# Loading the weights of six stages one stage ahead, into buffers that lie apart

## What was changed

Six stages get (part of) their loads one stage early: l0s during l0a, l0f during l0s, l1f during l1s, the query weight alone of l2a during l1f, l2f during l2x, and l3x during l3s. A class `Ahead` holds the buffers, one semaphore and the list of loads; the buffers are taken ahead of the stage that issues the loads, on a chosen side of SBUF, so that they share no bytes with it. The loads are issued by SyncE, in most stages behind the stage's own loads. The stage that uses them waits for all loads of its group at once; l3x moves the wait for its output weight to SyncE. The arithmetic stays as it is.

```diff
+class Ahead:
+    def __init__(self, core, name, side):
+        self.nc, self.name, self.side, self.ctx = core.nc, name, side, ExitStack()
+        self.loaded = core.nc.alloc_semaphore(f"{name}_loaded_ahead")
+        self.tensors, self.loads = {}, []
+        core.ahead[name] = self
+
+    def add(self, name, shape, src):
+        self.tensors[name] = self.ctx.enter_context(self.nc.sbuf_tensor(f"{self.name}_{name}", shape, F32, side=self.side))
+        self.loads.append((self.tensors[name], src))
+
+    def issue(self):
+        for dst, src in self.loads:
+            self.nc.sync.dma_start(dst[:], src).then_inc(self.loaded, 16)
+
+    def wait(self, engine):
+        engine.wait_ge(self.loaded, 16 * len(self.loads))
...
+def bit_ffn_ahead(core, layer, side):
+    ahead, name, dram = Ahead(core, f"l{layer}f", side), f"l{layer}f", core.dram
+    ahead.add("lanes", [16, D * 1024 // 16], dram[f"{name}_lanes"])
+    ahead.add("w1", [P, DC, 2048], chunked(dram[f"{name}_w1"], 2048))
+    ahead.add("w2", [P, 8, D], chunked(dram[f"{name}_w2"], D))
...
 def small_head_attention(core, layer):
...
+    early, following = core.ahead.pop(name, None), None
+    if layer in (0, 1):
+        following = bit_ffn_ahead(core, layer, "left")
+    if layer == 3:
+        following = quantised_ahead(core, "right")
+    with Stage(core, name, early) as st:
...
                 if projected:
                     sp.dma_start(wo[:], chunked(dram[f"{name}_wo"], D)).then_inc(wo_loaded, 16)
+                if following:
+                    following.issue()
...
 def bit_ffn(core, layer):
...
-                sp.dma_start(lanes[:], dram[f"{name}_lanes"]).then_inc(lanes_loaded, 16)
-                for dst, src in loads:
-                    sp.dma_start(dst, src).then_inc(loaded, 16)
+                if following:
+                    following.issue()
+                early.wait(sp)
...
-                act.wait_ge(lanes_loaded, 16)
+                early.wait(act)
...
 def rotary_attention(core):
...
-                sp.dma_start(wq[:], chunked(dram["L2_attn_Wq"], H * HD)).then_inc(wq_loaded, 16)
                 for dst, src in ((cosT, "l2a_cosT"), (sinT, "l2a_sinT"), (mask, "causal_add_64"), (keep, "causal_mul_64")):
...
-                            pe.wait_ge(wq_loaded, 16)
+                            early.wait(pe)
```

More of the change, by code:

```diff
@@ L51, in __init__ @@
         self.lower, self.upper = psum[:, 0, :], psum[:, 1, :]
+        self.ahead = {}
 class Stage:
-    def __init__(self, core, name):
-        self.core, self.nc, self.name = core, core.nc, name
+    def __init__(self, core, name, early=None):
+        self.core, self.nc, self.name, self.early = core, core.nc, name, early
     def __enter__(self):
@@ L66, in __exit__ @@
         self.ctx.close()
+        if self.early:
+            self.early.ctx.close()
+            self.sems.append(self.early.loaded)
         if kind is None:
@@ L126, in pool, with small_head_ahead, query_weight_ahead, mixed_ffn_ahead @@
                                      ).then_inc(self.rstd_ready, 1)
+def small_head_ahead(core, layer, side):
+    ahead, name = Ahead(core, f"l{layer}s", side), f"l{layer}s"
+    for n in ("wq", "wk", "wv"):
+        ahead.add(n, [P, DC, D], chunked(core.dram[f"{name}_{n}"], D))
+    ahead.add("ctxT", [P, DC, TOK], chunked(core.dram["ctxT"], TOK))
+    return ahead
+def bit_ffn_ahead(core, layer, side):
[3 more added lines that the diff above has]
+    ahead.add("w2", [P, 8, D], chunked(dram[f"{name}_w2"], D))
+    if layer == 1:
+        ahead.add("had", [P, DC, D], chunked(dram["hadamard"], D))
+    else:
+        ahead.add("w_norm", [P, D], dram["L0_ffn_w_norm"].partition_broadcast(P))
+    return ahead
+def query_weight_ahead(core, name, src, side):
+    ahead = Ahead(core, name, side)
+    ahead.add("wq", [P, DC, 2048], chunked(core.dram[src], 2048))
+    return ahead
+def mixed_ffn_ahead(core, side):
+    ahead, dram = Ahead(core, "l2f", side), core.dram
+    ahead.add("w1", [P, DC, D], chunked(dram["L2_ffn_W1"], D))
+    ahead.add("w2", [P, DC, 8], chunked(dram["L2_ffn_W2"], 8))
+    ahead.add("b1", [P, D], dram["L2_ffn_b1"].partition_broadcast(P))
+    ahead.add("b2", [P, 8], dram["L2_ffn_b2"].partition_broadcast(P))
+    ahead.add("vw", [P, DC, 512], chunked(dram["l2f_v"], 512))
+    ahead.add("uw", [P, 4, D], chunked(dram["l2f_u"], D))
+    return ahead
+def quantised_ahead(core, side):
+    ahead, dram = Ahead(core, "l3x", side), core.dram
+    ahead.add("wq", [P, DC, D], chunked(dram["L3_xattn_Wq"], D))
+    ahead.add("wkv", [P, DC, 2 * D], chunked(dram["L3_xattn_Wkv"], 2 * D))
+    ahead.add("bq", [P, D], dram["L3_xattn_bq"].partition_broadcast(P))
+    ahead.add("bkv", [P, 2 * D], dram["L3_xattn_bkv"].partition_broadcast(P))
+    ahead.add("ctxT", [P, DC, TOK], chunked(dram["ctxT"], TOK))
+    return ahead
 def load_start(core):
@@ L211, in latent_attention @@
     HALVES = (LOWER, UPPER)
+    following = small_head_ahead(core, 0, "right")
     with Stage(core, "l0a") as st:
@@ L559, in rotary_attention @@
     HALVES = (LOWER, UPPER)
-    with Stage(core, "l2a") as st:
-        wq, wk, wv = (st.sb(n, [P, DC, H * HD]) for n in ("wq", "wk", "wv"))
+    early = core.ahead.pop("l2a")
+    with Stage(core, "l2a", early) as st:
+        wq = early.tensors["wq"]
+        wk, wv = (st.sb(n, [P, DC, H * HD]) for n in ("wk", "wv"))
         wo = st.sb("wo", [P, H, D])
@@ L572, in rotary_attention @@
         norm = Norm(st)
-        (wq_loaded, wk_loaded, wv_loaded, wo_loaded, tables_loaded, xc_ready, xT_made, xT_ready) = st.signals(
-            "wq_loaded wk_loaded wv_loaded wo_loaded tables_loaded xc_ready xT_made xT_ready")
+        (wk_loaded, wv_loaded, wo_loaded, tables_loaded, xc_ready, xT_made, xT_ready) = st.signals(
+            "wk_loaded wv_loaded wo_loaded tables_loaded xc_ready xT_made xT_ready")
         (q_made, q_scaled, q_swapped, q_ready, k_made, k_scaled, k_swapped, k_ready, v_made, v_ready) = st.signals(
@@ L858, in small_head_attention @@
     name = f"l{layer}s"
-    with Stage(core, name) as st:
-        wq, wk, wv = (st.sb(n, [P, DC, D]) for n in ("wq", "wk", "wv"))
+    early, following = core.ahead.pop(name, None), None
[4 more added lines that the diff above has]
+    with Stage(core, name, early) as st:
+        wq, wk, wv = (early.tensors[n] if early else st.sb(n, [P, DC, D]) for n in ("wq", "wk", "wv"))
         own = st.sb("own", [P, HC])
-        front_loads = [(w[:], chunked(dram[f"{name}_{n}"], D)) for w, n in ((wq, "wq"), (wk, "wk"), (wv, "wv"))]
+        front_loads = [(w[:], chunked(dram[f"{name}_{n}"], D)) for w, n in ((wq, "wq"), (wk, "wk"), (wv, "wv")) if not early]
         tables = [(own[:], dram[f"own_head_{HD}"])]
         if cross:
-            ctxT, cT = st.sb("ctxT", [P, DC, TOK]), st.sb("cT", [P, DC, P])
+            ctxT, cT = early.tensors["ctxT"] if early else st.sb("ctxT", [P, DC, TOK]), st.sb("cT", [P, DC, P])
         else:
@@ L917, in _ @@
                     sp.dma_start(dst, src).then_inc(front_loaded, 16)
-                if cross:
+                if cross and not early:
                     sp.dma_start(ctxT[:], chunked(dram["ctxT"], TOK)).then_inc(ctx_loaded, 16)
@@ L954, in turn_probs @@
                     last.then_inc(pT_made, 1)
-                pe.wait_ge(front_loaded, 16 * len(front_loads))
+                if early:
+                    early.wait(pe)
+                else:
+                    pe.wait_ge(front_loaded, 16 * len(front_loads))
                 def turn_input(f):
@@ L1131, in copy_context @@
                     nc.gpsimd.tensor_copy(cT[:], ctxT[:, :, bass.ts(t, P)]).then_inc(cT_ready, 1)
-                if cross:
+                if early:
+                    early.wait(pool)
+                elif cross:
                     pool.wait_ge(ctx_loaded, 16)
@@ L1260, in _ @@
                 pipelined_by_three(dve, turn)
+QUERIES_AHEAD = {1: ("l2a", "L2_attn_Wq")}
 def bit_ffn(core, layer):
@@ L1281, in bit_ffn @@
     NB = len(blocks) + 1
-    with Stage(core, name) as st:
-        w1, w2 = st.sb("w1", [P, DC, 2 * HID]), st.sb("w2", [P, HC, D])
+    early, following = core.ahead.pop(name), None
+    if layer in QUERIES_AHEAD:
+        following = query_weight_ahead(core, *QUERIES_AHEAD[layer], "right")
+    with Stage(core, name, early) as st:
+        w1, w2, lanes = (early.tensors[n] for n in ("w1", "w2", "lanes"))
         t1, t2 = st.sb("t1", [P, DC, 2 * HID], BF16), st.sb("t2", [P, HC, D], BF16)
-        lanes = st.sb("lanes", [LANES, D * HID // LANES])
         by_lanes = 0 if rotated else NB - 1
@@ L1291, in bit_ffn @@
         ones = st.sb("ones", [P, P])
-        loads = [(w1[:], chunked(dram[f"{name}_w1"], 2 * HID)), (w2[:], chunked(dram[f"{name}_w2"], D))]
         if rotated:
-            had = st.sb("had", [P, DC, D])
-            loads.append((had[:], chunked(dram["hadamard"], D)))
+            had = early.tensors["had"]
```

(45 more changed lines are left out.)

## What the kernel has to compute

```python
x = _layernorm(x + _L0_attn_ref(x, L0_attn_Wq_down, ...), axis=-1)
x = _layernorm(x + _L0_xattn_ref(x, ctx_2048, L0_xattn_Wq, L0_xattn_Wk, L0_xattn_Wv), axis=-1)
x = _layernorm(x + _L0_ffn_ref(x, L0_ffn_w_norm, L0_ffn_w_gv, L0_ffn_w_out), axis=-1)
x = _layernorm(x + _L1_attn_ref(x, L1_attn_Wq, ...), axis=-1)
x = _layernorm(x + _L1_xattn_ref(x, ctx_2048, ...), axis=-1)
x = _layernorm(x + _L1_ffn_ref(x, L1_ffn_w_gate, L1_ffn_w_up, L1_ffn_w_down), axis=-1)
x = _layernorm(x + _L2_attn_ref(x, L2_attn_Wq, L2_attn_Wk, L2_attn_Wv, L2_attn_Wo), axis=-1)
x = _layernorm(x + _L2_xattn_ref(x, ctx_2048, ctx_2048, ...), axis=-1)
x = _layernorm(x + _L2_ffn_ref(x, L2_ffn_U, L2_ffn_V, L2_ffn_W1, L2_ffn_b1, L2_ffn_W2, L2_ffn_b2), axis=-1)
x = _layernorm(x + _L3_attn_ref(x, L3_attn_w_project, L3_attn_w_out), axis=-1)
x = _layernorm(x + _L3_xattn_ref(x, ctx_2048, L3_xattn_Wq, L3_xattn_bq, L3_xattn_Wkv, L3_xattn_bkv, ...), axis=-1)
x = _layernorm(x + _L3_ffn_ref(x, L3_ffn_router_w, ...), axis=-1)
```

```python
scale = jnp.clip(jnp.mean(jnp.abs(w)), EPS)
q = jnp.clip(jnp.round(w / scale), -1.0, 1.0) * scale
```

## The kernel as it stood

| what | value |
|---|---|
| median of 3 executions | 5533.56 us |
| the profiled execution | 5528.96 us, span 5527.2 us |
| TensorE matmul, VectorE, ScalarE, GpSimd busy | 79%, 63%, 39%, 12% of the span |
| DMA | 36 GB/s in the mean |

### One profiled run, no edit

One profiled execution on the slowest core, in us unless ns is written; L12 is line 12 of the kernel. 1 busy time (PEld: TensorE's weight loads), 2 busy tenths in 40 slices (PEclk: granted clock), 3 DMA queues, 4 the chain that ended last, 5 costly groups with the idle time before them and its releaser, 6 DMA issues. The chain is left out here.

```text
span 5527.2 us, 75382 instructions
## 1 busy us (share of the span) xinstructions
PE 4368.6 (79%) x27362; PEld 2746.5 (50%) x27362; DVE 3499.7 (63%) x5797; ACT 2128.4 (39%) x3545; POOL 662.1 (12%) x731
## 2 busy tenths in 40 slices
PE   8967634799999976545699986775588888799998
PEld 5645511466666655433588874453222222355554
DVE  6957767566666646578676664466889889622222
ACT  5645432232333222222244431232588888611110
POOL 3420000222223221000000001001000000000000
PEclk9988855999999988777799998997655555599999
DMA  1000010200000000100100000000388888600000
GB/s 55 0 22 0 0 31 0 79 0 0 0 0 0 0 29 0 33 0 0 63 1 0 0 1 28 8 0 27 68 158 161 159 158 161 132 12 23 11 23 15
DMA packets 575721, 201.47 MB, mean 36 GB/s; under 512 B 540881, under 2 KB 567377, under 8 KB 572514
## 3 DMA queue, kind: packets, MB, share of 16 engines
q1 hardware_dynamic: 575618, 200.10, 16.7%
HBM read 63.74 MB, written 2.10 MB: 12 GB/s over the span
## 5 line engine op out<-in xcount | busy, mean ns | idle before, releaser
L2635 ACT ACTIVATE l3x_e<-psum,l3x_bias,l3x_ps_now 128x512 int16<-128x512 f32 (+1 forms) x768 | 697.9, 916 | 144.7 <-DVE l3x_bias L2714 140.7
L2580 PE MATMUL psum<-l3x_kT,l3x_q_now 64*128 64x512 bf16 x1024 | 527.0, 616 | 166.3 <-ACT l3x_e L2635 143.2
L2708 DVE TENSOR_REDUCE l3x_top<-psum 128x1 f32<-128x512 f32 (+1 forms) x768 | 619.1, 862 | 27.6 <-PE psum L2580 25.8
L2580 PEld LDWEIGHTS psum<-l3x_kT,l3x_q_now 64*128 64x128 bf16 x1024 | 85.6, 105 | 458.6 <-ACT l3x_e L2635 413.1
L2908 DVE TENSOR_TENSOR l3f_h<-psum,l3f_sg 128x512 f32<-128x512 f32 x128 | 88.5, 692 | 352.1 <-PE psum L2801 351.9
L2841 ACT ACTIVATE l3f_sg<-psum 128x512 f32<-128x512 f32 x128 | 76.5, 598 | 561.9 <-PE psum L2801 561.9
L2801 PE MATMUL psum<-l3f_xT,l3f_gate_w 128*128 128x512 f32 x512 | 242.6, 596 | 2.4 <-DVE l3f_h L2908 1.7
L2801 PE MATMUL psum<-l3f_xT,l3f_up_w 128*128 128x512 f32 x512 | 241.2, 593 | 0.0
L2813 PE MATMUL psum<-l3f_down_w,l3f_h 128*128 128x256 f32 x1024 | 225.6, 379 | 0.0
L2813 PEld LDWEIGHTS psum<-l3f_down_w,l3f_h 128*128 128x128 f32 x1024 | 194.6, 190 | 38.4 <-issue 13.4
L2588 PEld LDWEIGHTS psum<-l3x_v_int,l3x_pT 128*128 128x128 f16 x4096 | 129.3, 105 | 155.5 <-issue 147.5
(11 more groups left out here) (611 smaller groups left out, 9634.4 us busy)
## 6 DMA issues: line engine op xcount, KB each, us to landing
l3x_pT<-l3x_e SPq DMA_TRANSPOSE x256, 4.3
l3f_gate_w<-in_l3f_gate SPq DMA_DIRECT2D x8, 512.0 KB, 3.6
l3f_up_w<-in_l3f_up SPq DMA_DIRECT2D x8, 512.0 KB, 4.4
l3f_down_w<-in_l3f_down SPq DMA_DIRECT2D x8, 512.0 KB, 5.6
X<-in_x SPq DMA_DIRECT2D x1, 2048.0 KB, 8.4
l0a_wo<-in_L_attn_Wo SPq DMA_DIRECT2D x1, 2048.0 KB, 12.4
l0s_ctxT<-in_ctxT SPq DMA_DIRECT2D x1, 2048.0 KB, 10.9
l0f_w<-in_l0f_w SPq DMA_DIRECT2D x1, 2048.0 KB, 16.5
```

What stands on the lines that cost most here:

```text
L2580: last = nc.tensor.matmul(place(h, part)[:, b * BANK:(b + 1) * BANK], q_now[rows, h, :], kT[rows, h // 2, (first + b) * BANK:(first + b + ...
L2635: nc.scalar.activation(e[:, h % E_BUFS, keys(part)], place(h, part), ACT.Exp, bias=bias[:, h:h + 1], scale=ps_now[:, h:h + 1], accum_out=t ...
L2708: nc.vector.tensor_reduce(top3[:, h, g:g + 1], place(h, part), X_AXIS, ALU.max)
```

## Forecast, written ahead of the run

The prediction took waits for loads behind the barriers at six stage heads as time of the whole program; 10.4 + 13.5 + 11.7 + 11.7 + 6.1 + 8.4 = 61.8 us saved gave 5471 us, range 5455 to 5490.

## Measured

Change in run time: -1.1%.

The changed kernel took 5478.72 us (median of 4, 5470.0 to 5484.17) beside 5536.07 us for the kernel before (median of 4, 5530.32 to 5545.8): ratio 0.9893, 95% interval 0.9871 to 0.9915. That is 59 us less by the ratio (0.0107 x 5536).

The account below looks back on a forecast made before the run.

Parts of the forecast that it names:

- 10.4 (l0s): Head of l0s: GpSimd's first copy no longer sits waiting for the context, 10.4 us less.
- 13.5 (l3x): Head of l3x: GpSimd's first copy no longer waits for its load and follows the memsets ahead, 13.5 us less.
- 11.7 twice (l0f, l1f): Heads of l0f and l1f: ScalarE's 13.86 us sum over the lanes begins earlier, 11.7 us less in each.
- 6.1 (l2a): Head of l2a: first product starts when its input is ready, 6.1 us less; key weight lands during the query products.
- 8.4 (l2f): Head of l2f: first transpose starts once the token copy it needs is over, 8.4 us less.
- What was said to be added: Added cost called small: early loads on nearly idle queues behind the stages' own loads, one more semaphore cleared per stage.
- The rival that the early loads would lower the granted clock of l3x: Large early loads and moved buffers slow stages or lower l3x's clock (0.56 before): about 5550 us; slower by over 0.3%: 0.02.
- The step that failed: First tile of some stages: TensorE's shorter idle stretches may keep its clock higher, worth a few us at most.

## Afterwards

### Why the prediction was right

**The result.** 5471 us was forecast, with a range of 5455 to 5490 and a chance of 0.96 of a gain over 0.3%; 5478.72 us was measured, and 5474.2 in a second set, 1.1% under the kernel before each time. Of the 8 us by which the forecast was low, 2.5 come from the kernel before, which stood at 5533.56 us and had a median of 5536.07 beside the changed kernel.

**The main cause.** The gain is the load waits at the heads (the starts) of six stages. All engines meet in a barrier between stages, and in the kernel before the loads were issued only behind it, so the first work stood still for them: from the last tile of the stage ahead to the first work that needs a load (the gap of a head) it took 79.1 us over the six heads, and in the changed kernel 18.2 us, 60.9 us less. Putting the waits back, by loading everything a second time at each stage's start with early loads and new buffers kept, gave 5538.62 us beside 5532.31: the whole gain gone. Removing the waits of l0f and l1f alone gave 5514.38 us, a ratio of 0.996, or 22 us, where the two gaps shrank by 23.4 us. No other part of the change moved the time by more than the intervals.

**The sum of the waits.** The forecast added 10.4 (l0s), 13.5 (l3x), 11.7 twice (l0f, l1f), 6.1 (l2a) and 8.4 (l2f) to 61.8 us. Measured in the first pair of traces, in that order: 10.2, 13.0, 11.7 twice, 6.0 and 8.3. (The 6.1 should have been 6.2, from 2691.74 to 2697.91.) The term of l3x is the least certain: with the wait its gap was 14.4 to 17.1 us in five traces, and 4.1 without it. In l0f and l1f the first work is ScalarE's sum, in l2a and l2f a product, in l0s and l3x GpSimd's copy. In l0f and l1f ScalarE's sum over the 16 lanes still lasts 13.86 us and TensorE still waits for it, so the full landing time of the last load (20.3 us after the first issue in l0f) was not to be had; only the 11.7 us by which that sum starts earlier were. In l2a the key weight did land in time: its products followed those of the query without a wait for it.

**What was said to be added.** The forecast held the early traffic and the new places of the buffers to cost little. New buffers without early loads took 5532.8 us beside 5532.32 (ratio 1.0001). The early traffic would cost where it shares the queue with a load that is waited for: where the context of l0s was loaded again just ahead of l0f's 4 MB it landed after 14.2 and, in another kernel, 12.4 us and not 10.9, and the heads of l0s were 4 and 2 us longer. In the changed kernel early loads follow a stage's own ones in l1s and l2x among others, and there the waits hardly grew: 10.3 and 9.3 us in two traces for the context of l1s, where it had been 9.8, and 14.3 and 14.5 us for the biases of l2x, where it had been 14.2 and 15.2. The first early load of l1s was issued 6.1 us behind that context. The Trainium skill (DMA: Bandwidth & Descriptors, section Queues, rings and completion order) says of the queues of SyncE and ScalarE that a later transfer's write may be finished ahead of an earlier one's; the later landing of the earlier load here fits a sharing of the engines by both, though this trace doesn't show in which order bytes were written.

The rival that the early loads would lower the granted clock of l3x and bring about 5550 us did not come true. From the last tile of l3s to its own last, l3x took 1029.9 us at 0.54 in the kernel before (0.56 had been read for it) and 1016.5 us at 0.54 in the changed one, 13.4 us less where its gap shrank by 13.0. Busy time of each engine, granted clock, DMA share and GB/s, before and changed:

```profile
3772.98:4802.90 1029.92, 785.16 (x5638) 289.29 (x5638) 881.73 (x1755) 776.71 (x1648) 75.37 (x148) 0.54 0.71 134
```

```profile
3741.30:4757.80 1016.50, 784.71 (x5638) 288.79 (x5638) 881.68 (x1756) 776.76 (x1648) 75.56 (x148) 0.54 0.71 133
```

**The step that failed.** TensorE's shorter idle time was said to keep it, perhaps, at a higher clock for the first tile of some stages, worth a few us. No head shows it. Over the first 20 us from the first work of the head the granted clock was 0.59 in l0s, 0.50 in l0f and l1f and 0.76 in l3x, before and after; in l2f it was 0.91 before and 0.75 and 0.87 in two traces after. In l2a the gap fell from 9.4 to 3.4 us, and the first 64 query products took 8.92 us before, 10.15 and 9.43 us after. Busy time, granted clock, DMA share and GB/s during them, kernel before:

```profile
2697.90:2706.80 8.90, 8.89 (x64) 8.77 (x65) 1.23 (x1) 2.01 (x2) 0.00 (x0) 0.82 1.02 425
```

changed kernel:

```profile
2663.70:2673.80 10.10, 10.10 (x64) 9.97 (x65) 1.23 (x1) 2.02 (x2) 0.01 (x1) 0.71 0.89 349
```

and the kernel with the new buffers but its loads at each stage's start, whose gap in l2a was 9.7 us:

```profile
2690.50:2700.60 10.10, 10.10 (x65) 9.97 (x65) 1.23 (x1) 2.01 (x2) 0.00 (x0) 0.72 1.01 416
```

The clock was at its lower level (1.2 GHz) for longer in the last two. So the slower products of the changed kernel are not the work of the shorter gap: with a gap of 9.4 to 9.7 us they took 8.79, 8.82, 8.92, 10.09 and 10.09 us in five traces. The Trainium skill (TensorE: Matmul & The Clock Gate, section Part 1: The HAM clock gate) says that the same kernel has different numbers of matmuls at the lower clock from run to run, by the phase of the gate when the kernel starts; the seven values here, 8.79 to 10.15 us, vary in that way, though no run here shows that phase. Why a shorter gap gives no higher clock is seen in the stretch from the end of l1f to the first query product, again before and changed:

```profile
2675.00:2697.90 22.90, 3.61 (x18) 2.12 (x19) 7.70 (x18) 1.77 (x3) 1.34 (x3) 0.50 0.30 105
```

```profile
2647.00:2663.70 16.70, 3.62 (x18) 2.11 (x19) 7.49 (x18) 1.77 (x3) 1.33 (x3) 0.50 0.02 5
```

TensorE was busy only 3.6 us in either, and the clock was at the lower level throughout: it had fallen in the last tiles of the stage ahead, before the gap began, so taking the load wait out of the gap could not hold it up.

**The first pair of traces misled by 16 us.** Their spans differ by 44.8 us, not by the 60.9 us of the heads. The profiled execution of the kernel before was 7.1 us under its median and that of the changed kernel 5.5 us over its own. In a second trace of the changed kernel (span 5472.8, 54.4 us less) 6.5 of the 16 us were left. One stage, l0s, took 320.2 and 316.5 us in two traces of the kernel before, and 311.0 us with its loads at its start but the buffers in their new places. What remains between the heads (60 us against the mean of two traces) and the timed 59 and 58 us is smaller than the intervals, 47 to 71 and 49 to 66 us. Open is a small part: outside the six gaps the three traces without early loads have 5448 to 5450 us and the four with them 5455 to 5464, while the medians of the timed runs, less the same gaps, are 5454 to 5458 and 5456 to 5461. In l1a, in which nothing was changed, all four traces with early loads were longer than the three without, by 1 to 9 us of slower matmuls. A real cost of a few us in the early traffic is not excluded.

### What to carry to other kernels

Where stages are divided by a barrier and each loads its own weights behind it, the worth of loading one stage ahead is read head by head: from the end of the last tile to the first work that names a load, less what still runs there (memsets, the copy of the tokens, or a sum like the 13.86 us one), and not the landing time of the load. Issue the early loads behind every load that the running stage still waits for, and leave room between them: right behind a wanted load they made it land later (14.2 and 12.4 us for 10.9), and 6 us behind it the wait hardly moved (10.3 and 9.3 us for 9.8); what distance is enough was not measured. A difference of two spans under 20 us in a kernel of 5.5 ms is judged by timed runs, and the gaps by their own rows, since one stage alone moved by 9 us between traces, and a profiled execution lay up to 7 us from its kernel's median. Before a slower or faster row is put down to the change, look for it in the traces that lack the change: the slow query products of l2a were there too.

### What the runs showed of the hardware that was not expected

- The same instructions of one stage differ by 3% in time between traces, in part with the granted clock: l0s took 311.0 us at 0.85 (loads at the stage's start, buffers moved), and 316.5 and 320.2 us at 0.82 in two traces of the kernel before.
- The same 64 query products of l2a took 8.79 to 10.15 us in seven traces, at a granted clock of 0.83 to 0.71, whether TensorE had waited for their weight or not.
- A 2 MB load landed 14.2 and 12.4 us after its issue in two kernels with 4 MB issued right behind it on the same queue, and 10.9 and 10.3 us in two without.
- SyncE was busy with a single issue for 10.5 us with 4 MB in flight: the norm weight of l0f, issued behind its large loads, in both kernels. In two kernels that load the 2.8 MB of l0s just ahead of these it was 20.5 and 20.1 us. In the changed kernel it does this during l0s, where nothing waits for it.
